# Gates and the residual's bias moved into the prologue of an attention, recurrence and FFN kernel

**Profiler page.** The page is one execution under the profiler, slowest core; times in us unless marked ns, Lnnn a source line. Parts: engine busy times, 40 slices in busy tenths (PEclk is TensorE's granted clock), DMA queues, the critical chain, the costliest instruction groups (busy, mean ns, idle before and its releaser), DMA issues. The chain is left out here.

```text
span 1808.7 us, 44565 instructions
## 1 busy us (share of the span) xinstructions
PE 1648.9 (91%) x17460; PEld 596.2 (33%) x17464; DVE 1520.7 (84%) x1717; ACT 1390.4 (77%) x2835; POOL 1188.7 (66%) x1138
## 2 busy tenths in 40 slices
PE   4898589999999999999999999999999999997844
PEld 2553113332333333323333333233333232332722
DVE  3556889999989999999899999988999999821777
ACT  2453158889888888898888888988888889997333
POOL 1100568777877787777777777877788888860720
PEclk9898569999999999999999999999999999999875
DMA  2685442314222422241224222322243221201702
GB/s 84 216 258 170 115 96 62 91 58 106 59 69 84 111 64 84 66 98 59 69 84 112 65 83 69 95 59 69 84 113 81 82 88 34 77 8 40 243 21 82
DMA packets 115345, 163.19 MB, mean 90 GB/s; under 512 B 30081, under 2 KB 57793, under 8 KB 115137
## 3 DMA queue, kind: packets, MB, share of 16 engines
q1 hardware_dynamic: 112608, 158.74, 30.5%
q10 hardware_dynamic: 2528, 1.64, 0.3%
HBM read 121.87 MB, written 38.01 MB: 88 GB/s over the span
## 5 line engine op out<-in xcount | busy, mean ns | idle before, releaser
L1429 DVE TENSOR_REDUCE pmax<-PS 128x2 f32<-128x1024 f32 (+2 forms) x1120 | 1205.4, 1130 | 87.2 <-PE PS L1228 66.0
L1382 ACT ACTIVATE probs<-PS 128x512 f32<-128x512 f32 (+3 forms) x2304 | 1150.1, 576 | 158.0 <-PE PS L1266 79.4
L1293 PE MATMUL PS<-probs,V_g 128*17 128x256 f32 (+3 forms) x5064 | 395.8, 385 | 4.1 <-ACT o_t L1403 3.7
L1136 POOL TENSOR_TENSOR v_exp<-v_exp,k_rows 128x512 f32<-128x512 f32 x256 | 322.0, 1286 | 30.7 <-DMA v_exp<-qkv_t 30.6
L1266 PE MATMUL PS<-Q_st,K_st 50*128 50x512 f16 (+3 forms) x1408 | 289.0, 364 | 8.0 <-ACT probs L1382 6.5
L1178 POOL TENSOR_TENSOR state<-odd,q_rows 128x514 f32<-128x514 f32 x256 | 281.9, 1133 | 6.1
L1228 PE MATMUL PS<-K_st,Q_st 48*128 48x512 f16 (+3 forms) x1408 | 273.1, 357 | 0.2
L1293 PE MATMUL PS<-probs,V_first 128*17 128x256 f32 (+2 forms) x3296 | 265.3, 394 | 2.2 <-ACT o_t L1403 2.2
L1266 PE MATMUL PS<-Q_st,K_first 50*128 50x512 f16 (+3 forms) x896 | 194.5, 380 | 11.6 <-ACT probs L1382 5.7
L1228 PE MATMUL PS<-K_first,Q_st 48*128 48x512 f16 (+1 forms) x832 | 179.2, 392 | 18.5 <-DVE pmax L1429 18.3
L1167 POOL COPY carry<-odd 128x4 f32<-128x4 f32 x64 | 12.0, 188 | 252.8 <-DVE odd L1464 252.8
(11 more groups left out here) (170 smaller groups left out, 1471.8 us busy)
## 6 DMA issues: line engine op xcount, KB each, us to landing
v_exp<-qkv_t SPq DMA_DIRECT2D x256, 256.0 KB
qkv_t<-proj SPq DMA_DIRECT2D x24, 512.0 KB, 3.8
qk_parts<-parts SPq DMA_DIRECT2D x16, 512.0 KB, 5.3
Q_st<-qk_parts SPq DMA_DIRECT2D x192, 32.0 KB, 3.7
v_rows<-vaug SPq DMA_DIRECT2D x8, 544.0 KB, 6.1
xin<-x SPq DMA_DIRECT2D x8, 512.0 KB, 6.3
k_rows<-qkv_t SPq DMA_DIRECT2D x16, 256.0 KB, 4.2
q_rows<-qkv_t SPq DMA_DIRECT2D x16, 256.0 KB, 6.2
```

The source lines that it names most:

```text
L1136: pool.tensor_tensor(v_exp[:, n % RING], v_exp[:, n % RING], k_rows[:, b % 2], ALU.mult)\
L1293: mm = pe.matmul(PS[h * VW:h * VW + VN, out_bank(g, s), first:end], v[:, kt, h * VN:(h + 1) * VN], probs[:, tile % P_SLOTS, h, first - r * ...
L1382: act.activation(probs[:, tile % P_SLOTS, h, 0:CH - r * P], PS[:, step[5], 0:CH - r * P], ACT.Exp, scale=SCORE_SCALE).then_inc(exp_done, 1)
L1429: dve.tensor_reduce(pmax[:, s % 2, pair * TPC + j:GH * TPC:PAIRS * TPC, blk], PS[:, bank:bank + SIDES, 0:width], AX.X, ALU.max).then_inc(m ...
```

**Timings so far.**

| what | value |
|---|---|
| median of three runs | 1811.47 us |
| the profiled execution | 1810.45 us, span 1808.7 us |
| prologue's end, 180 to 210 us: VectorE, TensorE, GpSimd busy | 25.4, 16.0, 19.2 of 30 us |
| middle, 260 to 1640 us: TensorE, VectorE, ScalarE, GpSimd busy | 1355.8, 1253.1, 1232.2, 1080.9 of 1380 us |
| last stage, 1710 to 1730 us: VectorE, TensorE, GpSimd, ScalarE busy | 18.9, 15.4, 15.2, 8.3 of 20 us |
| DMA engines' busy share, 60 to 120 and 120 to 140 us | 0.70 and 0.87 |

**Task.**

```python
# x: (4096, 256); 16 heads of 16 channels
xn = layernorm(x)
q, k, v = split(xn @ Wqkv_w + Wqkv_b)
y_softmax = causal_softmax(q @ k.T / 4) @ v
# recurrence over the 4096 tokens, one 16 x 16 state for each head
state = retention * state + Gamma * outer(v_t, k_t / 4)
y_stp_t = (W_static + state) @ q_t
alpha = sigmoid(gelu(xn @ gate_w1 + gate_b1) @ gate_w2 + gate_b2)   # one for each token and head
y = alpha * y_softmax + (1 - alpha) * y_stp
x1 = x + y @ out_w + out_b
out = x1 + fp8_linear(layernorm(x1))   # one scale, from the largest entry of all
```

**Modification.** The gate is finished in the prologue: GpSimd adds the logits' bias and the one, ScalarE takes the exponential, VectorE the reciprocal, so that z holds alpha; TensorE turns it, ScalarE makes 1 - alpha, and a DMA writes that to HBM. In the middle stage each sweep of the recurrence loads its slice, and GpSimd multiplies the queries by it. The recurrence's result is stored in another row order, in two DMAs in place of one. GpSimd makes x + out_b in the prologue, which SyncE stores and the last stage loads in place of x. In the last stage GpSimd multiplies the loaded softmax result by alpha, TensorE turns that, VectorE adds the recurrence's result, and the lists of the four engines are shorter. Lines of removed functions are cut to the first one.

```diff
+                    def store_x(it, par):
+                        sp.wait_ge(xb_made, it * 2 + par + 1)
+                        sp.sem_inc(beats, 1)
+                        sp.dma_start(xb_tiles[:, bass.ds(it * (2 * TPC) + par * TPC, TPC), :], xb[:, :, :])\
+                            .then_inc(xb_stored, 16)
+
...
+                    def residual(c1):
+
+                        pool.wait_ge(x_loaded[(c1 - 1) % 2], 16 * ((c1 + 1) // 2))
+                        pool.wait_ge(xb_stored, 16 * c1)
+                        pool.tensor_tensor(xb[:, :, :], xin[:, (c1 - 1) % 2],
+                                           outb_sb[:, :].unsqueeze(1).broadcast_to([P, TPC, D]), ALU.add).then_inc(xb_made, 1)
...
                     for c1 in range(3, NCH + 1):
                         power(c1)
+                        residual(c1)
...
+                    pool.wait_ge(z_evac, NCH + 1)
+                    pool.tensor_tensor(z[:, :, :], z[:, :, :], b2_sb[:, :].unsqueeze(1).broadcast_to([P, NT, H]), ALU.add)\
+                        .then_inc(logits_biased, 1)
+                    pool.wait_ge(gate_exp, 1)
+                    pool.tensor_tensor(z[:, :, :], z[:, :, :], ones[:, 0:1].unsqueeze(1).broadcast_to([P, NT, H]), ALU.add)\
+                        .then_inc(gate_sum, 1)
...
+                        if pairs_made == GATE_AT + 2:
+
+                            pe.wait_ge(gate_ready, 1)
+                            pe.wait_ge(proj_evac, 7 * (NCH + 1))
+                            for n in range(TPC):
+                                mm = pe.transpose(PS[:, PROJ_BANK, n * P:(n + 1) * P],
+                                                  z[:, n * (NT // TPC):(n + 1) * (NT // TPC), :].rearrange("p a h -> p (a h)"),
+                                                  ident[:, :])
+                            mm.then_inc(gate_turned, 1)
...
+                    act.wait_ge(logits_biased, 1)
+                    act.activation(z[:, :, :], z[:, :, :], ACT.Exp, scale=-1.0).then_inc(gate_exp, 1)
+                    act.wait_ge(gate_turned, 1)
+                    act.activation(beta[:, :, :].rearrange("p n t -> p (n t)"), PS[:, PROJ_BANK, :], ACT.Identity,
+                                   bias=ones[:, 0:1], scale=-1.0).then_inc(beta_made, 1)
...
+                        if pairs_taken == GATE_AT:
+                            dve.wait_ge(gate_sum, 1)
+                            dve.reciprocal(z[:, :, :], z[:, :, :]).then_inc(gate_ready, 1)
...
+                        sp.dma_start(beta_rows[:, :], beta_t[half * HPH:(half + 1) * HPH, cols].unsqueeze(1)
+                                     .broadcast_to([HPH, HD, CH])).then_inc(beta_loaded, 16)
...
                         pool.wait_ge(kq_loaded[b % 2], g * 64 + 32 * (b // 2) + 32)
+                        pool.wait_ge(beta_loaded, (g * N_SWEEPS + b + 1) * 16)
+                        pool.sem_inc(beats, 1)
+                        pool.tensor_tensor(q_rows[:, b % 2, 1:1 + CH], q_rows[:, b % 2, 1:1 + CH], beta_rows[:, :], ALU.mult)\
+                            .then_inc(q_weighed, 1)
+                        pool.wait_ge(q_weighed, g * N_SWEEPS + b + 1)
                         pool.wait_ge(lag_ready, g * STEP_LAGS + b + 1)
-                        pool.tensor_tensor(kq[:, :], k_rows[:, b % 2, 0:CH:PLACES], q_rows[:, b % 2, 1:1 + CH:PLACES], ALU.mult)\
+                        pool.tensor_tensor(beta_rows[:, 0:PAIR], k_rows[:, b % 2, 0:CH:PLACES], q_rows[:, b % 2, 1:1 + CH:PLACES], ALU.mult)\
...
-                                sp.dma_start(y_stp_t[b % HALF, q * SIDE:(q + 1) * SIDE,
-                                                     bass.ds(g * (2 * CH) + (b // HALF) * CH + PAD, CH)]
-                                             .rearrange("p (e c) -> e p c", e=PLACES),
-                                             stp_sb[:, s % 2]).then_inc(stp_stored[s % 2], 16)
+                                for e in range(PLACES):
+                                    cols = bass.ds(g * (2 * CH) + (b // HALF) * CH + PAD + e * PAIR, PAIR)
+                                    sp.dma_start(y_stp_t[b % HALF, :, cols].rearrange("(h i) c -> i h c", i=HD)[q * BURST:(q + 1) * BURST],
+                                                 stp_sb[e * SIDE:(e + 1) * SIDE, s % 2]).then_inc(stp_stored[s % 2], 16)
...
-                            sp.wait_ge(diff_made, it * 2 + par + 1)
-                            sp.wait_ge(stp_turned, it * 2 + par + 1)
+                            sp.wait_ge(soft_turned, it * 2 + par + 1)
                             sp.sem_inc(beats, 1)
-                            sp.dma_start(soft[:, par], soft_rows[:, chunk(it, par)]).then_inc(soft_loaded[par], 16)
+                            sp.dma_start(soft[:, par], soft_rows[:, tiles(it, par), :]).then_inc(soft_loaded[par], 16)
+
+                            sp.wait_ge(y_added, it * 2 + par + 1)
+                            sp.sem_inc(beats, 1)
                             sp.dma_start(stp[:, par], y_stp_t[:, :, bass.ds(it * (2 * CH) + par * CH + PAD, CH)]
-                                         .rearrange("f p t -> p f t")).then_inc(soft_loaded[par], 16)
-
-                            sp.wait_ge(xb_made, it * 2 + par + 1)
+                                         .rearrange("f p t -> p f t")).then_inc(stp_loaded[par], 16)
+
+                            sp.wait_ge(x1_made, it * 2 + par + 1)
                             sp.sem_inc(beats, 1)
                             sp.dma_start(xres[:, par], x_rows[:, chunk(it, par)]).then_inc(x_again[par], 16)
...
-                    def weigh(it, par):
...
-                    def residual(it, par):
...
-                    pipeline(pool, (1, residual), (0, weigh), (2, power))
+                    def weigh(it, par):
+
+                        pool.wait_ge(soft_loaded[par], it * 16 + 16)
+                        pool.sem_inc(beats, 1)
+                        pool.tensor_tensor(soft[:, par].rearrange("p j (h v) -> p j h v", h=H),
+                                           soft[:, par].rearrange("p j (h v) -> p j h v", h=H),
+                                           z[:, tiles(it, par), :].unsqueeze(3).broadcast_to([P, TPC, H, HD]),
+                                           ALU.mult).then_inc(soft_weighed, 1)
+
+                    pipeline(pool, (0, weigh), (1, power))
...
-                    def turn_stp(it, par):
...
-                    def turn_y(it, par):
...
+                    def place(j):
+
+                        return slice(j % 2 * PAIR + j // 2 * P, j % 2 * PAIR + (j // 2 + 1) * P)
+
+                    def in_order(bank, j):
+
+                        return PS[:, bank, :].rearrange("r (e j c) -> r j c e", e=PLACES, j=TPC)[:, j]
+
+                    def turn_soft(it, par):
+
+                        pe.wait_ge(soft_weighed, it * 2 + par + 3)
+                        pe.wait_ge(y_added, it * 2 + par + 1)
                         for c in range(HALF):
                             for j in range(TPC):
-                                mm = pe.transpose(PS[:, 4 + c, j * P:(j + 1) * P], y[:, par, j, c * P:(c + 1) * P],
-                                                  ident[:, :])
-                        mm.then_inc(y_turned, 1)
+                                mm = pe.transpose(in_order(2 * par + c, j), soft[:, par, j, c * P:(c + 1) * P], ident[:, :])
+                        mm.then_inc(soft_turned, 1)
 
                     def project(it, par):
 
-                        pe.wait_ge(yt_evac, it * 4 + par * 2 + 4)
-                        pe.wait_ge(x1_made, it * 2 + par + 2)
+                        pe.wait_ge(y_added, it * 2 + par + 3)
+                        pe.wait_ge(x1_made, it * 2 + par + 1)
                         for j in range(TPC):
                             for c in range(HALF):
-                                mm = pe.matmul(PS[:, 6 + j // 2, (j % 2) * D:(j % 2 + 1) * D],
-                                               y_t[:, par, c, j * P:(j + 1) * P], outw_sb[:, c, :],
+                                mm = pe.matmul(PS[:, 4 + 2 * par + j // 2, (j % 2) * D:(j % 2 + 1) * D],
+                                               y_t[:, par, c, place(j)], outw_sb[:, c, :],
                                                start=(c == 0), stop=(c == HALF - 1))
                         mm.then_inc(attn_ready, 1)
 
-                    pipeline(pe, (0, turn_stp), (2, project), (1, turn_y))
+                    pipeline(pe, (0, turn_soft), (1, project))
...
-                    def columns(it, par):
...
-                    act.wait_ge(gate_chain, 1)
-                    act.activation(alpha[:, :, :], z[:, :, :], ACT.Exp, scale=-1.0).then_inc(gate_exp, 1)
-                    pipeline(act, (1, columns), (2, normalise))
+                    pipeline(act, (0, normalise))
...
-                    def difference(it, par):
...
-                    def merge(it, par):
...
+                    def add_recurrence(it, par):
+
```

(101 more changed lines are left out.)

**After the run.** New time over old: 1.0245, so slower.

The kernel became slower: 1854.92 us median (1850.51 to 1856.05, four runs) against 1811.74 us (1811.42 to 1812.39, four runs), a ratio of 1.0245 (95% interval 1.0228 to 1.0261). The profiled execution took 1856.05 us, with a span of 1854.1 us.

A forecast was written before the change was run, and what follows sets the result against it. A loop through the engines' lists, 13.5 us per chunk, was taken to bound the last stage: 35 us more there, 3 us more in the prologue, about 1 us or nothing for stores and query products; 1849 us, range 1836 to 1857.

The forecast's parts named there:

- this loop: Last stage's first pipeline: projection, x1 with statistics and power, product, turn, next projection; one chunk per 13.5 us.
- The first projection: Last stage: starts about 4.6 us earlier, near 1679.2, since one product and one turn go ahead of it.
- The drain behind the seventh projection: End of the last stage's first pipeline: the last two chunks drain in about 18 us, an estimate, to 1778.
- The products on the queries hide, or cost about 1 us; GpSimd has 300 us idle: Middle stage: GpSimd's added products, with the stores of x + out_b, hide or cost about 1 us.
- The prologue was forecast 3 us longer: Prologue: the reciprocal, 3.35 us, moves from under the first loads into VectorE's run of maxima, 3 us more.
- the added stores of x + out_b: Stores that, with the products on the queries, were to hide or cost about 1 us.
- TensorE busy 6.5 of 13.5 us, as in the FFN with a clock of 0.50, so I take the slow durations: Last stage: slow TensorE durations, 4.52 us for the projection and 1.96 for the transposes.
- The way to the other side: Last stage: products run ahead of the power, VectorE paces at about 6 us per chunk; time about 1800 us; faster 0.06.

**Why the prediction was right, and where it was off.**

**The main cause is the order of two entries in GpSimd's list.** In the changed kernel alpha's product for chunk k+1 comes after the power of chunk k-1. The power needs x1's statistics, x1 needs the projection, TensorE projects only after turning the next chunk, and the turn needs the product. The prediction read this loop from the lists and priced it by rows at 13.5 us for each chunk; the trace has 13.5 us on average (1689.49 to 1770.70 for six). The stage was forecast 35 us longer and became 35.4 us longer. With nothing changed but the power, put one chunk further back in GpSimd's list, the kernel took 1821.8 us in place of 1854.9: 33 of the 43 us are that order. With GpSimd's list left as it is and TensorE projecting before it turns, the kernel took 1833.1 us, 22 us less, so TensorE's order is a link of the loop too.

The Trainium skill says the same of the queues in general: in "TensorE: Matmul & The Clock Gate", section "Architectural detail: the array is 16× 32×32, not 1× 128×128", that VectorE, ScalarE and each GpSimd core take instructions strictly first in, first out. The trace agrees: the softmax result's load for the product that ran at 1712.32 was issued at 1695.88, and a first load of that kind was issued at 1677.25 and used at 1681.35, 4.1 us later; the product still waited until the power's second product had ended at 1712.31.

**The other terms of the sum.** The first projection, forecast 4.6 us earlier against the stage's start, came 4.3 us earlier (12.2 us after the first load in place of 16.5). The drain behind the seventh projection, forecast 18 us, took 17.8. The forecast of 1849 us was 6 us below the median, and since the last stage came as forecast, the miss lies ahead of it:

- "The products on the queries hide, or cost about 1 us; GpSimd has 300 us idle": this step failed. The middle stage lost 5.1 us up to its last scan (the recurrence's scan on VectorE), and 0.7 us with the product on the queries left out. Over four profiled executions with the product the loss ran from 2.6 to 7.2 us, so the cause is shown and its size only roughly. An engine's idle total said nothing about its late moments. The first product stands in the way of the first lag matmul, which TensorE waits for in order: a wait of 0.59 us for the load of 1 - alpha and the product itself, 1.26 us, put that matmul from 7.7 to 9.7 us after the middle stage's start (189.93 to 197.64 before, 194.76 to 204.44 after). Later the scans' delay grows at three places only, by 1.2, 1.6 and 1.0 us at the 44th, 55th and 60th of 64; elsewhere it grows by at most 0.3 us and once falls by 0.9.
- The prologue was forecast 3 us longer and was 4.8. The reciprocal took 3.34 us, as the row of before had said. The rest, 1.6 us, arose before it. There the added stores of x + out_b, said to hide, ran while the DMA engines' busy share rose from 0.87 to 1.02 (120 to 140 us), but no run isolates them; the prologue's end lay between 190.5 and 194.8 us in five executions with the same prologue, so a part of it may be chance.
- "TensorE busy 6.5 of 13.5 us, as in the FFN with a clock of 0.50, so I take the slow durations": the durations came true (turn 1.97, projection 4.51), the likeness did not. The clock was 0.50 in the turn and rose within the projection, as the rows under "The clock within the loop" show. The projection's 4.52 us had been read from a row of before with a mean clock of 0.80 (1683.8 to 1688.3), much like the 0.82 here. At a mean of 0.56, with TensorE's list turned round, one took 6.58 us. So the size was right by the row that was chosen, not by the reason given for it.

**The way to the other side was priced too well.** The prediction said that with the products ahead of the power VectorE would pace the stage at about 6 us per chunk, which saves some 14 us, for 1800 us. Its own terms give 10 us: a first projection at 1679.2, six chunks of 6 us and a drain of 18 end at 1733.2, where the stage before ended at 1743.3. With that order the chunk took 8.15 us and the kernel 1821.8 us, for a second loop came up: SyncE's load of the softmax result stands behind its wait for an earlier x1, two chunks in 16.2 us. With that load put ahead as well the chunk took 6.6 us and the kernel 1809.6 us, 0.9992 of the kernel before. So the gain that the lighter VectorE list holds is there: in the profiled execution 68.8 us passed from the last stage's first load to the maximum, 75.8 before (58.0 and 59.3 of it from the first projection on). The 7.3 us by which the first load came later used it up; in the changed kernel these were 10.0 us.

**What to carry to other kernels.**

When stages are taken out of a software pipeline, write down for each engine which entry of its list stands ahead of which, and follow the waits round until they close: the time of such a loop, divided by the chunks that it handles, is a bound beside each engine's busy time, and one lag changed from 1 to 2 was worth 33 us here. Opening one loop brings up the next, which may run through a DMA queue's list, so price each one before taking an engine's busy time as the limit. Idle time of an engine in total does not show that one more instruction is free; look at the slots that others wait for in order.

**What the runs showed that I had not expected.**

**The clock within the loop.** Busy time by stretch of the changed kernel, over a turn, a projection, the gap behind it and the next turn (us from the span's start, length, busy us of TensorE's matmuls, its weight loads, VectorE, ScalarE and GpSimd, TensorE's granted clock, DMA share, GB/s):

```profile
1700.90:1702.70 1.80, 1.78 (x9) 1.79 (x10) 0.00 (x0) 0.00 (x0) 0.00 (x0) 0.50 0.21 80
1702.70:1707.20 4.50, 4.39 (x17) 3.41 (x16) 1.23 (x1) 0.00 (x0) 0.00 (x0) 0.82 0.00 0
1707.20:1714.30 7.10, 0.00 (x0) 0.00 (x0) 4.47 (x12) 1.84 (x4) 3.14 (x3) 0.78 0.58 171
1714.30:1716.20 1.90, 1.82 (x9) 1.83 (x10) 0.00 (x0) 0.23 (x1) 0.00 (x0) 0.50 0.51 193
```

Each turn runs at 0.50 (1.2 GHz), behind 7 us without a matmul; the clock rises during the projection, to a mean of 0.82, and has fallen again by the next turn. So the loop also slows its own TensorE links: turn and projection take 1.97 and 4.51 us here, and 1.09 and 3.62 us in the kernel before, where the clock was 1.00 from 1690 to 1730 us and TensorE's gaps were under 2 us. By these rows some 1.8 of the 13.5 us are the clock, an estimate.

**A scan that waits for GpSimd.** One scan of the recurrence and GpSimd's product beside it in the timeline, after the change and then before it (start us, duration us, engine, line, operation):

```profile
1439.45 2.58 POOL L1204 TENSOR_TENSOR v_exp<-v_exp,k_rows 128x512 f32<-128x512 f32 x2
...
1441.39 1.74 DVE L1532 TENSOR_TENSOR_SCAN odd<-decay_x,sums 128x516 f32<-128x516 f32 x1
```

```profile
1430.58 1.29 POOL L1136 TENSOR_TENSOR v_exp<-v_exp,k_rows 128x512 f32<-128x512 f32 x1
...
1432.41 1.22 DVE L1464 TENSOR_TENSOR_SCAN odd<-decay_x,sums 128x516 f32<-128x516 f32 x1
```

Before, GpSimd's product had ended at 1431.87 when the scan began, and the scan took 1.22 us. After, the product ran until 1442.03, the scan had begun at 1441.39, and it took 1.74 us, ending 1.1 us after the product. The Trainium skill, "SBUF — State Buffer", section "SBUF: two separate sides", has VectorE and GpSimd share a port pair that is locked for the whole of an instruction, when VectorE reads two inputs from SBUF and GpSimd reads there too. These rows agree. But such longer scans are not what the product on the queries cost. Without that product six of the 64 scans still took over 1.3 us, 4.5 us more in all than at 1.22 us each (eight and 5.7 us with it, three and 2.2 us before), and yet the last scan came only 0.7 us late against the middle stage's start.
